# A macaron block of two local-attention layers: output projection and residual per tile, or once per batch over 512 tokens

## The chip, the cores and the metric

One Trainium2 chip, one core. The metric is the device time of one execution of the whole program in microseconds; the runs before are given with their median.

## The reference

The input x has 4 batches of 512 tokens with 128 channels, in fp32. The program computes a half-weighted feed-forward block, an attention block and the half-weighted feed-forward block again:

```
x = x + 0.5 * ffn(layernorm(x))
x = x + attn(layernorm(x))
x = x + 0.5 * ffn(layernorm(x))
```

Each `ffn` is itself two transformer layers with local attention (8 heads of 64, windows of 64 tokens that look back one window):

```
for l in range(2):
    h = shift_token(x)                       # upper half of the channels one token back
    q, k, v = split(h @ wqkv[l])
    q, k = rotary_xpos(l2norm(q) * qs, l2norm(k) * ks)
    o = local_attention(q, k, v)             # [tokens, 512]
    x = x + o @ wo[l]                        # the output projection and residual of this case
    h = (layernorm(shift_token(x)) * g + b) @ w1[l] + b1
    a, g = split(h)                          # 341 channels each
    x = x + (a * gelu(g)) @ w2[l] + b2
```

The program runs this layer four times, twice in each block, over 4 batches of 512 tokens: 16 batch-layers of four tiles of 128 tokens, 64 tiles in all.

## The kernel before, in words

Activations are kept transposed, channels on the 128 partitions and tokens along the free dimension: yT is the layer's input, zT its state after attention. The upper 64 partitions of both are stored one token later, which makes the token shift free. Each engine has its own program, written out by hand; the engines meet through semaphores that count tiles (`num(t)` is 16 L + 4 b + j) or batches.

`layers(block_no)` runs two layers. For each (layer L, batch b, tile j) every engine calls its `step(L, b, j)`, and a step works on five tiles of the pipeline at once (`stages`): t0 is the newest (q, k, v products and norms), t1 the one before (rotation and transposes), t2 (scores, row maximum, softmax), t3 (transposed probabilities, product with v), and t4, four tiles back and so in the batch before (output projection and residual). The MLP of a batch runs in step j = 3 (`mlp_due`), when t4 is that batch's last tile. After the two layers come four steps with nothing new (`live=False`), the drain.

The order of one step on each engine:

- PE (L703): scores of t2 (L607 mask, L620 and L622), `project(t4)` (L655), p's transposes of t3 (L636), q's product of t0 (L578 to L580), in step 3 the mean-centring product (L666), the k and v products, in step 3 the variance product (L671), the q/k transposes of t1 (L597), `pv(t3)` (L651), and in step 3 the MLP's products L686, L693 and L699.
- DVE (L1354): the row maxima (L1252), in step 3 `residual(t4)` (L1274, L1275), `rotate` (L1223), eviction of p (L1267), in step 3 the copy of the centred values (L1282), the rest of the rotation (L1234), in steps 0 to 2 `residual(t4)`, the reciprocal (L1260), sums of squares of t0 (L1197, L1201), a q eviction (L1244), the low part of the next input (L1191), and `normalise` (L1209). In step 3 the MLP's multiplications (L1295) and its result y (L1299, L1301) come last.
- ACT (L1053): softmax (L998), eviction of p (L1008), in step 3 the square for the variance (L1040), squares of t0 (L952), in step 3 the inverse deviation (L1022, L1026), q and k evictions (L979, L987), `o_evict` (L1011, L1016), the heads' inverse norms (L966, L970), the v eviction (L960), in step 3 the MLP's gelu.
- POOL (L1587): the sine part of the rotation (L1564, two instructions), the first part of the rotated q (L1577), the softmax's division (L1583), the high part of the next input (L1550).

`o_ps` is PSUM bank 7. It is used in turn by `pv` (the attention output of a tile, four groups of 128 columns), by `project` (its first 128 columns), by the centring and variance products, and by the third gelu product. `o_evict` copies the output of pv into `oT`, 4 x 128 columns, the right-hand side of the projection: four accumulating matmuls with the four 128x128 blocks of wo. `residual` adds yT and writes the tile's columns of zT in two instructions, one for each half of the partitions. Three waits tie them: `pv` of a tile waits for the residual of the tile before (`z_done`, n), `o_evict` waits for the projection before (`wo_done`, n), and the centring product waits for the residual of the batch's last tile.

## Time and profile before

| | us |
|---|---|
| median of 3 runs | 1103.16 |
| lowest and highest run | 1101.59, 1109.63 |
| the profiled execution | 1108.2 |
| its span, first to last instruction | 1105.6 |
| a steady batch, from one start of L659 in step 0 to the next | 47.7 (262.14 to 309.80) |

Engines are named PE (matmuls), PEld (its weight loads), DVE, ACT, POOL and SP. In a timeline a row is the start in us, the duration in us, engine, line, operation, output and inputs with shapes and a count of merged instructions; square brackets hold the idle time of the engine in front of it and what released it. Durations of matmuls overlap, so the spacing of the starts tells what they cost.

### The profile page before, as it was taken

The page shows a single profiled execution, that of the slowest core. Times are in us where ns is not written, and L with a number is a line of the kernel's source. Part 1 is how long each engine was busy: PE and PEld are TensorE (multiplying, and loading weights), DVE is VectorE, ACT ScalarE, POOL GpSimd, SP SyncE. Part 2 cuts the span into 40 slices and gives each one's busy share as a digit, 9 for nine tenths or more (in the row PEclk, how much of TensorE's full clock was granted, in tenths as well). Part 3 has the DMA queues.
Part 4 walks back from the last instruction along what each step waited for, and adds up shares of the span by engine and source line. Part 5 has one row for each costly group of instructions (what it writes and reads, how often), then busy time and mean ns, then how long its engine had stood idle before and what let it go on. Part 6 is the DMA issues. An engine that isn't in the chain of part 4 may idle for free. (4 is left out here: it accounts for less than half of the span.)

```text
span 1105.6 us, 23922 instructions
## 1 busy us (share of the span) xinstructions
PE 970.3 (88%) x8487; PEld 667.3 (60%) x8487; DVE 814.5 (74%) x1365; ACT 675.4 (61%) x1839; POOL 435.6 (39%) x355
## 2 busy tenths in 40 slices
PE   6778999989999986789999997789999999999966
PEld 3666667676676745245656553676766767676652
DVE  4788879797787873476867754887877978788752
ACT  3457677767766754334655464577677667777742
POOL 3455456354554632210100004573645436364510
PEclk8789999999999998769989899899999999999996
DMA  7001000010100100211202010010101001000110
GB/s 220 21 20 29 20 19 19 20 30 21 30 19 19 28 9 16 81 44 46 71 19 88 3 59 10 20 25 17 27 20 28 20 20 31 19 19 20 28 34 15
DMA packets 30476, 36.06 MB, mean 33 GB/s; under 512 B 5527, under 2 KB 21191, under 8 KB 30407
## 3 DMA queue, kind: packets, MB, share of 16 engines
q1 hardware_dynamic: 28935, 34.62, 12.0%
q8 instruction: 41, 0.67, 0.3%
q10 hardware_dynamic: 1152, 0.52, 0.2%
q14 instruction: 28, 0.23, 0.1%
q0 software_dynamic: 320, 0.01, 0.0%
HBM read 7.68 MB, written 1.05 MB: 8 GB/s over the span
## 5 line engine op out<-in xcount | busy, mean ns | idle before, releaser
L998 ACT ACTIVATE arena<-PS,arena 128x128 f32<-128x128 f32 x512 | 180.3, 378 | 146.4 <-DVE arena L1252 146.4
L1564 POOL TENSOR_TENSOR arena<-arena,sinT 128x512 f32<-128x512 f32 x128 | 187.5, 1486 | 187.3 <-DVE arena L1209 187.3
L1583 POOL TENSOR_TENSOR arena<-arena 128x1024 f32<-128x1024 f32 x64 | 121.4, 1897 | 71.2 <-DVE arena L1260 71.2
L620 PEld LDWEIGHTS PS<-arena 128*64 128x64 f32 x1024 | 112.3, 139 | 44.5 <-issue 40.2
L620 PE MATMUL PS<-arena 128*64 128x128 f32 x1024 | 126.4, 277 | 13.8 <-DVE arena L1244 12.2
L622 PE MATMUL PS<-arena 128*64 128x128 f32 x1024 | 127.7, 279 | 0.0
L1577 POOL TENSOR_TENSOR arena<-arena 128x256 f32<-128x256 f32 x64 | 70.0, 1094 | 145.0 <-DVE arena L1223 141.5
L622 PEld LDWEIGHTS PS<-arena 128*64 128x64 f32 x1024 | 112.2, 139 | 0.0
L998 ACT ACTIVATION_READ_ACCUMULATOR arena<-PS,arena 128x1 f32 x512 | 111.1, 217 | 0.0
L597 PE MATMUL PS<-C,arena 128*128 128x128 f32 x512 | 70.4, 282 | 37.2 <-POOL arena L1577 29.1
L578 PE MATMUL PS<-wqkv_s,h_in 128*128 128x512 f32 x192 | 90.0, 469 | 11.8 <-DVE h_in L1191 8.1
L597 PEld LDWEIGHTS PS<-C,arena 128*128 128x128 f32 x512 | 58.1, 145 | 65.1 <-POOL arena L1577 36.0
L1252 DVE TENSOR_REDUCE arena<-PS 128x4 f32<-128x512 f32 x128 | 84.1, 684 | 13.0 <-PE PS L622 11.6
L1209 DVE TENSOR_TENSOR arena<-PS,arena 128x1024 f32<-128x1024 f32 x64 | 78.3, 1223 | 18.9 <-ACT arena L970 18.8
L1123 ACT ACTIVATE arena<-PS 128x1024 f32<-128x1024 f32 x64 | 65.0, 1024 | 43.8 <-PE PS L816 43.5
L1223 DVE TENSOR_TENSOR arena<-arena,cosT 128x1024 f32<-128x1024 f32 x64 | 88.1, 1376 | 0.7
L800 PE MATMUL PS<-arena 72*128 72x128 bf16 (+3 forms) x256 | 73.9, 332 | 13.1 <-DVE arena L1468 4.1
L1197 DVE TENSOR_REDUCE arena<-arena 128x16 f32<-128x1024 f32 x64 | 76.3, 1192 | 9.4 <-ACT arena L952 9.4
L651 PE MATMUL PS<-arena 128*64 128x64 f32 x2048 | 73.7, 225 | 7.8 <-ACT arena L1008 2.8
L580 PE MATMUL PS<-wqkv_s,h_in 128*128 128x512 f32 x192 | 78.5, 409 | 0.0
L579 PE MATMUL PS<-wq_low,h_in 128*128 128x512 f32 x192 | 78.1, 407 | 0.0
L952 ACT ACTIVATE arena<-PS 128x1024 f32<-128x1024 f32 x64 | 66.9, 1045 | 18.4 <-PE PS L580 17.7
(154 smaller groups left out, 2169.9 us busy)
## 6 DMA issues: line engine op xcount, KB each, us to landing
arena<-arena SPq DMA_DIRECT2D x128, 128.0 KB, 2.3
arena<-nsq SPq DMA_DIRECT2D x72, 128.0 KB
arena<-in_L_ffn_wqkv_dram SPq DMA_DIRECT2D x4, 768.0 KB, 5.8
out_dram<-arena SPq DMA_DIRECT2D x4, 256.0 KB, 2.3
arena<-constants_dram SPq DMA_DIRECT2D x1, 768.0 KB, 6.8
arena<-arena SPq DMA_DIRECT2D x48, 4.0 KB, 1.7
w_s<-in_L_ffn_w_dram SPq DMA_DIRECT2D x1, 682.0 KB, 8.1
arena<-in_L_attn_x_dram ACTq DMA_DIRECT2D x8, 64.0 KB, 3.5
```

Source lines behind the costliest of these rows:

```text
L578: mm(out, hi, w_hi, start=True, stop=False)
L579: mm(out, hi, w_lo, start=False, stop=False)
L580: return mm(out, lo, w_hi, start=False, stop=True)
L597: last = tr(tr_ps[:, i * 128:(i + 1) * 128], qr[:, i * 128:(i + 1) * 128], ident)
L620: mm(o[0:64].rearrange("p (a c) -> p a c", a=2), qz[:, h, 0:64], split, start=False, stop=h % 4 == 3)
L622: last = mm(o[64:128], qz[:, h, 64:128], keys, start=False, stop=h % 4 == 3)
L998: last = A(p_s[:, k, h, :], sc_ps[:, h * 128:(h + 1) * 128], ACT.Exp, bias=nmax[:, k, h:h + 1], accum_out=den[:, k, h:h + 1])
L1209: V.tensor_tensor(qn.rearrange("p (g d) -> p g d", d=DH), qk_ps.rearrange("p (g d) -> p g d", d=DH), rn.rearrange("p (g o) -> p g o", o=1) ...
L1223: V.tensor_tensor(rc.rearrange("p (c h d) -> p c h d", c=2, h=HEADS), qn.rearrange("p (c h d) -> p c h d", c=2, h=HEADS), cosT[:, L % 2, j ...
L1252: V.reduce_max(nmax[:, k, h], PS[:, 3 + half, :].rearrange("p (h n) -> p h n", h=4), AX, negate=True).then_inc(max_done if half else maxlo ...
L1564: last = P.tensor_tensor(rs[:, 512 * c:512 * c + 512].rearrange("p (h a d) -> p h a d", h=HEADS, a=2), swapped, sinT[:, L % 2, j, c, :].re ...
L1583: P.tensor_tensor(p_s[:, k, :, :], p_s[:, k, :, :], rden[:, k, :].rearrange("p (h o) -> p h o", o=1).broadcast_to((128, HEADS, 128)), ALU. ...
```

## The change

The projection is called only in step 3, over the 512 tokens of a batch. `oT` grows from 4 x 128 to 4 x 512 columns, and `o_evict` writes a tile's part into it. The four matmuls of `project` read 512 columns and fill the whole bank; `residual` adds 512 columns in two instructions. `wo_done` and `z_done` count batches, and `pv` waits for the eviction of the tile before in place of its residual. On DVE, `rotate` moves ahead of `residual` in step 3, and steps 0 to 2 have no residual.

```diff
-        oT = carve(4, 128)
+        oT = carve(4, SEQ)
...
                 if not (isinstance(b, int) and n == 0):
-                    pe.wait_ge(z_done, n)
+                    pe.wait_ge(oev_done, n)
...
                 for k in range(4):
-                    last = mm(o_ps[:, 0:128], wo_s[:, L % 2, k, :], oT[:, k, :], start=k == 0, stop=k == 3)
+                    last = mm(o_ps, wo_s[:, L % 2, k, :], oT[:, k, :], start=k == 0, stop=k == 3)
                 last.then_inc(wo_done, 1)
 
             def mlp_centre(t):
...
-                pe.wait_ge(z_done, num(t) + 1)
+                pe.wait_ge(z_done, 4 * L + b + 1)
...
-                if t4 is not None:
+                if mlp_due:
                     project(t4)
...
-                if not isinstance(t[1], int) or n:
-                    act.wait_ge(wo_done, n)
-                A(oT, o_ps.rearrange("p (k n) -> p k n", k=4), ACT.Copy).then_inc(oev_done, 1)
+                nq = 4 * t[0] + t[1]
+                if not isinstance(nq, int) or nq:
+                    act.wait_ge(wo_done, nq)
+                A(oT[:, :, 128 * t[2]:128 * t[2] + 128], o_ps.rearrange("p (k n) -> p k n", k=4),
+                  ACT.Copy).then_inc(oev_done, 1)
...
             def residual(t):
-                (L, b, j), n = t, num(t)
-                dve.wait_ge(wo_done, n + 1)
-                lo, up = slice(128 * j, 128 * j + 128), slice(128 * j + 1, 128 * j + 129)
-                V.tensor_tensor(zT[0:64, b, lo], o_ps[0:64, 0:128], yT[0:64, b, lo], ALU.add)
-                V.tensor_tensor(zT[64:128, b, up], o_ps[64:128, 0:128], yT[64:128, b, up],
+                L, b, _ = t
+                dve.wait_ge(wo_done, 4 * L + b + 1)
+                V.tensor_tensor(zT[0:64, b, 0:SEQ], o_ps[0:64, :], yT[0:64, b, 0:SEQ], ALU.add)
+                V.tensor_tensor(zT[64:128, b, 1:SEQ + 1], o_ps[64:128, :], yT[64:128, b, 1:SEQ + 1],
                                 ALU.add).then_inc(z_done, 1)
...
+                if t1 is not None:
+                    rotate(t1)
                 if mlp_due:
                     residual(t4)
-                if t1 is not None:
-                    rotate(t1)
                 if t3 is not None:
                     pt_evict(t3)
...
-                if t4 is not None and not mlp_due:
-                    residual(t4)
```

PE's row at a step 0, 1 or 2 of the loop over batches, before (L622 is the end of the scores, L659 the projection, L636 p's transposes, L578 to L580 the q product):

```order
L622 MATMUL PS<-arena 64x128
L659 MATMUL PS<-arena,wo_s 128x128 x4
L636 MATMUL PS<-C,arena 128x128 x8
L563 REGISTER_ALU
L578 MATMUL PS<-wqkv_s,h_in 128x512
```

The same place on PE in the changed kernel, where nothing stands between the scores and p's transposes:

```order
L622 MATMUL PS<-arena 64x128
L636 MATMUL PS<-C,arena 128x128 x8
L563 REGISTER_ALU
L578 MATMUL PS<-wqkv_s,h_in 128x512
L579 MATMUL PS<-wq_low,h_in 128x512
```

And the start of its step 3, with the one projection of the batch:

```order
L622 MATMUL PS<-arena 64x128
L659 MATMUL PS<-arena,wo_s 128x512 x4
L636 MATMUL PS<-C,arena 128x128 x8
L563 REGISTER_ALU
L578 MATMUL PS<-wqkv_s,h_in 128x512
```

The narrow projection is gone from steps 0 to 2; in step 3 one of 512 columns stands in its place, ahead of the same work.

DVE's row at step 3 before, from the row maxima to the reciprocal:

```order
L1252 TENSOR_REDUCE arena<-PS 128x4 x2
L1274 TENSOR_TENSOR zT<-PS,yT 64x128
L1275 TENSOR_TENSOR zT<-PS,yT 64x128
L1223 TENSOR_TENSOR arena<-arena,cosT 128x1024
L1267 COPY arena<-PS 128x512
L1282 COPY hc<-PS 128x512
L1234 TENSOR_TENSOR arena<-arena 128x768
L1260 RECIPROCAL arena<-arena 128x8
```

And after (the lines are one or two further down: L1225 is the rotation, L1275 and L1276 the residual, L1269 the eviction of p, L1283 the centred copy):

```order
L1254 TENSOR_REDUCE arena<-PS 128x4 x2
L1225 TENSOR_TENSOR arena<-arena,cosT 128x1024
L1275 TENSOR_TENSOR zT<-PS,yT 64x512
L1276 TENSOR_TENSOR zT<-PS,yT 64x512
L1269 COPY arena<-PS 128x512
L1283 COPY hc<-PS 128x512
L1236 TENSOR_TENSOR arena<-arena 128x768
L1262 RECIPROCAL arena<-arena 128x8
```

The rotation has moved ahead of the residual, and the residual has four times the columns.

## Rows read from the trace of the kernel before

**Rows 1.** The page, part 1: busy us of each engine, share of the span, instructions.
```profile
PE 970.3 (88%) x8487; PEld 667.3 (60%) x8487; DVE 814.5 (74%) x1365; ACT 675.4 (61%) x1839; POOL 435.6 (39%) x355
```
**Rows 2.** Groups by shape: count, busy us and mean ns, idle before.
```profile
L1307 DVE TENSOR_TENSOR yT<-PS,rstd 64x512 f32<-64x512 f32 x8 | 5.4, 678 | 0.5 <-ACT rstd L1026 0.3
```
**Rows 3.** Timeline of PE, steps 0 to 2 of a steady batch.
```profile
262.14 1.16 PE L659 MATMUL PS<-arena,wo_s 128*128 128x128 f32 x8
...
266.29 1.07 PE L597 MATMUL PS<-C,arena 128*128 128x128 f32 x8
...
271.31 1.16 PE L659 MATMUL PS<-arena,wo_s 128*128 128x128 f32 x8
...
276.25 1.06 PE L597 MATMUL PS<-C,arena 128*128 128x128 f32 x8 [0.86 <-POOL arena L1577]
...
290.76 1.16 PE L659 MATMUL PS<-arena,wo_s 128*128 128x128 f32 x8
```
**Rows 4.** Timelines of DVE, ACT and POOL, end of step 0 and step 1.
```profile
266.99 1.22 DVE L1197 TENSOR_REDUCE arena<-arena 128x16 f32<-128x1024 f32 x1 [0.40 <-ACT arena L952]
...
275.36 0.27 DVE L1274 TENSOR_TENSOR zT<-PS,yT 64x128 f32 x1
...
277.29 0.89 DVE L1201 TENSOR_SCALAR arena<-arena 128x16 f32<-128x16 f32 x1
...
279.44 1.22 DVE L1209 TENSOR_TENSOR arena<-PS,arena 128x1024 f32<-128x1024 f32 x1 [0.35 <-ACT arena L970]
...
277.36 0.59 ACT L979 ACTIVATE arena<-PS 64x512 f32<-64x512 f32 x1 [1.58 <-PE PS L597]
...
279.19 0.22 ACT L970 ACTIVATE arena<-arena 128x16 f32<-128x16 f32 x1
...
270.79 3.60 POOL L1564 TENSOR_TENSOR arena<-arena,sinT 128x512 f32<-128x512 f32 x2 [1.99 <-DVE arena L1209]
274.52 1.50 POOL L1577 TENSOR_TENSOR arena<-arena 128x256 f32<-128x256 f32 x1
276.25 1.90 POOL L1583 TENSOR_TENSOR arena<-arena 128x1024 f32<-128x1024 f32 x1 [0.24 <-DVE arena L1260]
```
**Rows 5.** Timelines of PE and DVE, step 3 of the same batch.
```profile
291.76 1.04 PE L636 MATMUL PS<-C,arena 128*128 128x128 f32 x8
...
293.35 1.02 PE L666 MATMUL PS<-zT,C 128*128 x2
...
296.10 1.12 PE L671 MATMUL PS<-nsq,C 128*128 128x512 f32 x2 [0.36 <-ACT nsq L1040]
...
299.52 2.83 PE L686 MATMUL PS<-hn,w_s 128*114 128x512 f32 x6
...
304.76 2.77 PE L699 MATMUL PS<-arena,w_s 114*128 114x512 f32 x6
...
309.80 1.16 PE L659 MATMUL PS<-arena,wo_s 128*128 128x128 f32 x8
...
292.08 0.28 DVE L1274 TENSOR_TENSOR zT<-PS,yT 64x128 f32 x1 [0.50 <-PE PS L659]
...
294.70 0.68 DVE L1282 COPY hc<-PS 128x512 f32<-128x512 f32 x1
```
**Rows 6.** Timeline of DVE, first batch of the second layer.
```profile
223.87 2.28 DVE L1223 TENSOR_TENSOR arena<-arena,cosT 128x1024 f32<-128x1024 f32 x1
```
**Rows 7.** Timeline of PE, the two drains.
```profile
429.16 1.15 PE L651 MATMUL PS<-arena 128*64 128x64 f32 x32 [1.37 <-DVE zT L1275]
...
438.94 1.13 PE L659 MATMUL PS<-arena,wo_s 128*128 128x128 f32 x8 [0.73 <-issue]
...
440.82 1.12 PE L666 MATMUL PS<-zT,C 128*128 128x512 f32 x2 [0.76 <-DVE zT L1275]
...
1076.66 2.08 PE L659 MATMUL PS<-arena,wo_s 128*128 128x128 f32 x8 [1.17 <-ACT arena L1140]
```

## The prediction

> **What bounds the kernel now.** Start with the busy shares of the whole span: PE 88%, DVE 74%, ACT 61%, POOL 39% [rows 1]. It looks like a kernel bound by PE, but that is an average over steps with different limits, so the next view is the timeline of PE over one batch, and then that of the other engines in the same stretch. Call the four steps of a batch 0, 1, 2 and 3; the MLP runs in step 3. In steady state a batch takes 47.7 us, and I count from one start of the projection (L659) to the next: step 0 is 262.14 to 271.31, 9.2 us; steps 1 and 2 together end at 290.76, 19.4 us; step 3 ends at 309.80, 19.0 us [rows 3, 5]. There are 16 batch-layers in all, 14 of them in this steady form and two in the drains, where the pipeline empties at the end of each block.
>
> Steps 1 and 2 are not bound by PE. Its transposes L597 wait 0.86 us for POOL's L1577 [rows 3]. The ring that sets the step is seen in the rows of the other engines [rows 4]: POOL rotates for 3.60 us (L1564, two instructions) from 270.79, then L1577 takes 1.50, PE transposes, ACT evicts from 277.36 and ends with the inverse norm L970 at 279.41, and DVE's L1209 starts at 279.44, having waited 0.35 us for it; when L1209 ends, POOL starts again. Neither a projection nor a residual stands in that ring. DVE's residual (L1274 at 275.36) lies beside it.
>
> Step 0 shows no wait on PE in front of the transposes at 266.29 [rows 3], but it isn't set by PE either: DVE waits 0.40 us for ACT's squares before L1197 at 266.99 [rows 4], and ACT reaches the squares only after its softmax, which waited for the MLP's last result.
>
> Step 3 is bound by PE. From the projection at 290.76 to the end of the last MLP product PE has hardly a gap: centre at 293.35, variance at 296.10 with 0.36 us of wait, then the MLP's products L686, L693 and L699 from 299.52 to 307.5 [rows 5]. What is added to PE here is added to the batch.
>
> **The change part by part.** (1) The projection's work on PE. Each fp32 matmul is two passes in the trace. Before, four matmuls of 128 columns are eight passes: 290.76 to 291.76, so 1.00 us, 0.125 a pass [rows 3, 5]. After, four matmuls of 512 columns are eight passes once a batch. Of such passes the MLP has twelve (L686 and L693) between 299.52 and 304.76: 5.24 / 12 = 0.437 us each [rows 5], so 8 x 0.437 = 3.5 us. Per batch PE has 4 x 1.0 = 4.0 us before and 3.5 after. The work falls by 0.5 us, but 3 x 1.0 leaves steps 0 to 2, and 2.5 us enters step 3.
>
> (2) The residual. Before: 0.28 us (L1274) and a twin as long in each step [rows 4, 5]. After: two instructions of 64x512; the nearest row is L1307, 64x512 out of PSUM, 678 ns [rows 2]: 1.4 us, in step 3 alone. So DVE loses 0.57 us in steps 0 to 2 and gains 0.8 in step 3.
>
> (3) Step 3 in order. Before, the first half of the residual starts 0.32 us after the following instruction of PE does (292.08 against 291.76). After: the projection is through issue at 290.76 + 3.5 = 294.26, residual 294.58 to 295.97. PE reaches centre 2.5 us later than now, at 295.85, so the longer residual is nearly hidden by p's transposes and q's product: centre at 296.0, +2.65. DVE's copy L1282 now starts at 294.70 because DVE is busy until then; after, it starts when centre is through (1.02 us), 297.1 to 297.8; ACT's square takes it to 298.5 and variance starts at 298.55, against 296.10: +2.45. Behind it all follows variance. Take +2.5 us. The rotation L1223, moved ahead of the residual, runs while DVE would only wait for the projection; without that place it would stand in the chain with 1.2 us.
>
> (4) What the narrow steps give back. In steps 1 and 2 PE waits for POOL as long as it is freed: nothing. DVE's L1201 lasts 0.89 us and ends at 278.18, when POOL's L1583 does (276.25 + 1.90 = 278.15) [rows 4]; L1583 starts when POOL is free (276.02) and DVE's reciprocal is there, and the reciprocal stands behind the residual. Without the residual L1583 starts at most 0.23 us earlier. In step 1 the ring through ACT swallows it, and DVE waits longer for L970. In step 2 it lets the scores of step 3 start about 0.2 us earlier, and in step 0 the same stall is shortened by about 0.2. I take -0.4 per batch. The bound above is nothing; the bound below is one whole projection, 1.0 us, won in step 0, the step without a wait on PE, on top of these 0.4. I stay near the upper one, because the row of L1197 shows step 0 waiting for ACT.
>
> The first batch of each block's second layer has a second form: there DVE's L1223 takes 2.28 us (223.87) instead of 1.2 [rows 6], and POOL isn't stretched. In that form the residual is in front of the chain over the reciprocal, so two steps in each of these two batches give 0.5 us: -2 us in all. Two forms fit a rule of the Trainium skill (SBUF — State Buffer, Who interferes with whom): a DVE instruction with two SBUF inputs contends with a GpSimd read of SBUF, and whoever issues first holds the other up. After the change it applies in step 3 as well, where L1223 now falls into the sine products; both ends of that are hidden by the wait for the projection.
>
> (5) The drains. In the first, pv (L651, 429.16) waits 1.37 us for the residual [rows 7]; with neither projection nor residual in front it comes 1.5 us earlier. The last projection starts at 438.94 and centre follows at 440.82, 1.9 us; after, 3.5 + 0.3 + 1.4 = 5.2, so +3.3, net +1.8. In the last drain the eight narrow passes take 2.08 us at half clock (1076.66, against 1.16) [rows 5, 7]. Wide ones take 7.0 if it stays so, and 5.2 if the clock comes back half way: +2.4 to +4.2 net. Together I take +5.
>
> (6) PV waits for ACT's eviction instead of the residual: that eviction was always done before. The eviction into a strided oT has the same number of elements: 0. No DMA is added or moved.
>
> Sum: 14 x (2.5 - 0.4) = 29.4, -2 for the second form, +5 for the drains: +32.4 us. The profiled execution took 1108.2 (span 1105.6) and would take 1141; the median of the runs is 5.0 lower, so the forecast is 1103.2 + 32.4 = 1136.
>
> The Trainium skill (TensorE: Matmul & The Clock Gate, Back-to-back issue gap) has another price: N / 2.4 GHz + 2.5 ns, about 216 ns for 512 columns. By it the projection would take 1.7 us, step 3 would grow by some 0.7 instead of 2.5, and the whole would be near no change. The rows of this kernel's own fp32 passes have twice that at the full clock, and I go by them.
>
> **Rivals.** A. The narrow steps are bound by PE and DVE after all, as 88% suggests. Then each gives 1.0 + 0.57, so a batch changes by 2.5 - 4.7 = -2.2: 14 x -2.2 + 5 = -26, 1077 us. It decides if PE's wait in front of L597 stays at 0.9 us instead of growing to 1.9. The POOL ring speaks against it.
> B. Only step 0 gives its projection back: 14 x (2.1 - 1.0) - 2 + 5 = +18, 1122 us. For it: no wait on PE there. Against it: L1197 waits for ACT.
> C. A narrow pass is held by its weight load and not by its columns, and a wide pass costs the same 0.125 us or little more. Then step 3 gains nothing on PE, the longer residual is hidden but for some 0.2, and with -0.4: 14 x -0.2 = -3, so 1100; with passes of 0.2 us PE gets 0.6 more, 14 x 0.2 = +3, so 1106. Against it: 0.437 for the MLP's passes, which load new weights each as well.
> D. PE's longer waits in steps 0 to 2 bring its clock to half at the projection: +3.5 per batch, 14 x 3.5 = +49 more, 1185 us. For it: 2.08 in the last drain, behind a wait [rows 7]. Against it: in steady state the trace has full clock with waits of 0.86.
>
> **How the numbers follow.** Forecast 0.77, A 0.03, B 0.10, C 0.06, D 0.04. The range leaves out A, C, D and takes in B: from 1117 (B with the drains at the low end) to 1150 (nothing given back, 14 x 0.4 = 6 more, with both drains at their upper ends, and a us per layer for a changed order of who holds whom on DVE and POOL). A measurement of this kernel can tell about 1% from no change. Faster by over 1%: A, 0.03. Within 1%: C and a little of B, 0.07. Slower by over 1%: 0.90.
>
> **What would show it.** In the profile after: L659 eight passes of 512 columns in 3.5 us; from projection to projection 50 us or so a batch against 47.7; centre 5.2 us after the projection instead of 2.6; PE's wait for L1577 in steps 1 and 2 near 1.9 us; L1209 in step 0 at nearly the same distance from the end of the MLP. The forecast is wrong if the wide passes are spaced under 0.3 us, or if steps 0 to 2 together get shorter by more than a microsecond.

## The result, and the profile after

| | before | after |
|---|---|---|
| median of 4 runs, us | 1106.39 | 1154.54 |
| lowest and highest run, us | 1101.59, 1111.45 | 1151.99, 1156.98 |
| span of the profiled execution, us | 1105.6 | 1151.7 |

The ratio is 1.0423 with a 95% interval from 1.0377 to 1.0468: the changed kernel is slower, by 48 us in the medians and 46 us in the profiled spans. The forecast was +32.4 us, 1136 us, with a range up to 1150. The sign was right, the loss is half as large again. Ratios here and below compare fast runs alone, which leaves out single slow ones of the kernel before and three of the ten of the experiment with the order on DVE (1119 us and more), while medians and lowest and highest take in all.

The experiments were run in several sessions, each with the kernel before beside them, whose median lies between 1103 and 1107 us. Between experiments compare the ratios, not the medians. A profile is one execution.

The page of the changed kernel, part 1, answers to [rows 1] (busy us, share of the span, instructions):

```profile
PE 978.3 (85%) x8103; PEld 640.5 (56%) x8103; DVE 793.1 (69%) x1269; ACT 676.7 (59%) x1839; POOL 455.5 (40%) x355
```

There are 384 fewer instructions on PE (48 narrow projections of eight), and yet PE is busy 8 us longer than before. If the passes kept their price, the 64 narrow projections and the 16 wide ones should take 0.5 us a batch less. Something on PE became dearer. The timeline of PE over one steady batch shows what; it answers to [rows 3, 5]:

```profile
151.07 3.70 PE L659 MATMUL PS<-arena,wo_s 128*128 128x512 f32 x8
154.61 1.04 PE L636 MATMUL PS<-C,arena 128*128 128x128 f32 x8
...
156.61 1.12 PE L666 MATMUL PS<-zT,C 128*128 x2 [0.25 <-DVE zT L1276]
...
159.18 1.13 PE L671 MATMUL PS<-nsq,C 128*128 128x512 f32 x2
...
177.01 1.06 PE L597 MATMUL PS<-C,arena 128*128 128x128 f32 x8 [0.98 <-ACT arena L1008]
...
186.89 1.94 PE L597 MATMUL PS<-C,arena 128*128 128x128 f32 x8 [2.00 <-POOL arena L1576]
188.76 1.84 PE L651 MATMUL PS<-arena 128*64 128x64 f32 x32
...
198.12 1.09 PE L597 MATMUL PS<-C,arena 128*128 128x128 f32 x8 [1.99 <-POOL arena L1576]
199.14 1.15 PE L651 MATMUL PS<-arena 128*64 128x64 f32 x32
...
202.66 3.70 PE L659 MATMUL PS<-arena,wo_s 128*128 128x512 f32 x8
```

What to see, from the top. The wide projection runs from 151.07 to the start of p's transposes at 154.61: 3.54 us, 0.44 a pass. Centre follows 5.54 us after it (2.59 before), with 0.25 us of wait for the residual, and variance 8.11 us after it (5.34 before): up to there step 3 has grown by some 2.8 us. In steps 1 and 2 PE waits 2.00 and 1.99 us for POOL's L1576, where it waited 0.86 us for L1577: the removed projection has turned into waiting. The batch takes 202.66 - 151.07 = 51.6 us.

The surprise is at 186.89. After one of the waits the same eight transposes take 1.94 us instead of 1.06, and pv takes 1.84 instead of 1.15. A batch later in the same trace shows them as they were; its projections start at 356.76 and 406.73, 49.97 us apart:

```profile
392.49 1.06 PE L597 MATMUL PS<-C,arena 128*128 128x128 f32 x8 [1.92 <-POOL arena L1576]
393.49 1.15 PE L651 MATMUL PS<-arena 128*64 128x64 f32 x32
...
402.19 1.09 PE L597 MATMUL PS<-C,arena 128*128 128x128 f32 x8 [2.00 <-POOL arena L1576]
```

The windows of the trace give the granted clock of both stretches (window, its length, busy us and instructions of PE, PEld, DVE, ACT and POOL, granted clock of PE, share of DMA, GB/s), and that of the two steady stretches of the program:

```profile
186.89:190.50 3.61, 3.61 (x40) 3.23 (x40) 2.49 (x4) 1.19 (x2) 1.84 (x2) 0.53 0.00 0
392.49:394.60 2.11, 2.11 (x41) 1.88 (x42) 2.08 (x3) 0.98 (x2) 1.86 (x2) 1.00 0.00 0
95.00:425.00 330.00, 295.45 (x2520) 198.95 (x2520) 243.72 (x339) 218.62 (x662) 169.57 (x131) 0.97 0.10 21
740.00:1090.00 350.00, 311.35 (x2698) 211.75 (x2697) 259.60 (x362) 232.45 (x714) 179.05 (x138) 0.97 0.10 22
```

From 186.89 on PE's clock is at its lower level of 1.2 GHz (0.53 on average over the stretch) and then back at 2.4. In the two stretches I count 12 such falls, each at the transposes or at pv behind a wait of 1.92 to 2.13 us. Ten lie in the twelve steady batches (the second to the seventh of each block's eight), all in step 1 or 2 and five in each; the two others (743.73 and 763.34) lie in the first batch of the second block. The same stretches of the kernel before have a granted clock of 1.00 and no fall:

```profile
87.00:401.00 314.00, 292.25 (x2734) 211.66 (x2728) 258.13 (x386) 223.78 (x684) 165.38 (x136) 1.00 0.11 23
740.00:1047.00 307.00, 286.15 (x2669) 207.15 (x2668) 251.20 (x379) 219.44 (x667) 158.03 (x130) 1.00 0.10 23
```

A fall costs 1.2 to 1.6 us of the batch: 51.5 us with it and 50.0 without.

DVE in step 3, to be read beside the order of the changed kernel:

```profile
152.09 1.31 DVE L1225 TENSOR_TENSOR arena<-arena,cosT 128x1024 f32<-128x1024 f32 x1
155.07 0.68 DVE L1275 TENSOR_TENSOR zT<-PS,yT 64x512 f32 x1 [1.67 <-PE PS L659]
155.77 0.69 DVE L1276 TENSOR_TENSOR zT<-PS,yT 64x512 f32 x1
...
157.76 0.69 DVE L1283 COPY hc<-PS 128x512 f32<-128x512 f32 x1 [0.58 <-PE PS L666]
```

The rotation lies inside DVE's wait for the projection, the residual takes 1.4 us as worked out, and the centred copy now waits for centre where it found it ready before [rows 5].

The last drain, which answers to [rows 7]:

```profile
1122.28 5.31 PE L659 MATMUL PS<-arena,wo_s 128*128 128x512 f32 x8 [1.18 <-ACT arena L1142]
...
1129.08 1.12 PE L666 MATMUL PS<-zT,C 128*128 128x512 f32 x2 [1.49 <-DVE zT L1276]
```

The wide projection starts at the lower clock and ends at the higher one: 5.3 us.

**The account.** The starts of the MLP's last product (L699), batch by batch, divide the program. Before they stand at 113.6 (first batch), 401.17 (seventh), 453.89 (eighth, in the drain), and 761.14, 1047.66 and 1095.39 in the second block; after at 116.31, 424.59, 477.13, 785.98, 1092.31 and 1141.89.

| stretch | change, us |
|---|---|
| up to the first batch of block 1 | +2.7 |
| six batches of block 1 | +20.7 |
| drain of block 1 | -0.2 |
| the middle and the first batch of block 2 | +1.6 |
| six batches of block 2 | +19.8 |
| last drain | +1.9 |

So twelve steady batches carry 40.5 of 46.5 us: 3.4 each. The forecast had 2.1 for each, less 2 for the second form. The middle holds the attention block, which no kernel here changes, beside the one first batch. From the eighth start of that last product to the ninth it takes 307.25 us before, 308.85 after and 301.9 to 308.3 in the other experiments, so the +1.6 is no more than its own scatter.

### The profile page after: what moved, and what is told of

Read it like the earlier page. It is cut to its first block and busy times, and to the rows that moved or that the text cites. A ratio compares the mean times of both kernels' runs of the same rounds, so it can differ in the third digit from the quotient of the medians.

```text
span 1151.7 us, 22983 instructions
## 1 busy us (share of the span) xinstructions
PE 978.3 (85%) x8103; PEld 640.5 (56%) x8103; DVE 793.1 (69%) x1269; ACT 676.7 (59%) x1839; POOL 455.5 (40%) x355
## 3 DMA queue, kind: packets, MB, share of 16 engines
q10 hardware_dynamic: 1152, 0.52, 0.2%
## 5 line engine op out<-in xcount | busy, mean ns | idle before, releaser
L1563 POOL TENSOR_TENSOR arena<-arena,sinT 128x512 f32<-128x512 f32 x128 | 205.1, 1623 | 220.1 <-DVE arena L1211 220.1
L597 PE MATMUL PS<-C,arena 128*128 128x128 f32 x512 | 76.8, 299 | 80.2 <-POOL arena L1576 63.2
L620 PEld LDWEIGHTS PS<-arena 128*64 128x64 f32 x1024 | 113.1, 140 | 36.4 <-issue 32.1
L620 PE MATMUL PS<-arena 128*64 128x128 f32 x1024 | 128.2, 280 | 4.5 <-DVE arena L1246 3.0
L622 PE MATMUL PS<-arena 128*64 128x128 f32 x1024 | 128.6, 280 | 0.0
L1576 POOL TENSOR_TENSOR arena<-arena 128x256 f32<-128x256 f32 x64 | 73.6, 1150 | 125.9 <-DVE arena L1225 119.9
L597 PEld LDWEIGHTS PS<-C,arena 128*128 128x128 f32 x512 | 62.3, 152 | 108.4 <-POOL arena L1576 55.2
L622 PEld LDWEIGHTS PS<-arena 128*64 128x64 f32 x1024 | 113.0, 140 | 0.0
L578 PE MATMUL PS<-wqkv_s,h_in 128*128 128x512 f32 x192 | 90.0, 469 | 12.8 <-DVE h_in L1193 9.1
L651 PE MATMUL PS<-arena 128*64 128x64 f32 x2048 | 84.7, 244 | 8.6 <-ACT arena L1008 6.3
L1125 ACT ACTIVATE arena<-PS 128x1024 f32<-128x1024 f32 x64 | 64.9, 1023 | 43.3 <-PE PS L816 43.0
L651 PEld LDWEIGHTS PS<-arena 128*64 128x64 f32 x2048 | 75.7, 156 | 21.9 <-issue 14.4
L1225 DVE TENSOR_TENSOR arena<-arena,cosT 128x1024 f32<-128x1024 f32 x64 | 83.9, 1311 | 0.2
L979 ACT ACTIVATE arena<-PS 64x512 f32<-64x512 f32 x64 | 37.9, 593 | 70.2 <-PE PS L597 69.8
L580 PE MATMUL PS<-wqkv_s,h_in 128*128 128x512 f32 x192 | 78.9, 411 | 0.0
```

The source lines that it names most:

```text
L578: mm(out, hi, w_hi, start=True, stop=False)
L580: return mm(out, lo, w_hi, start=False, stop=True)
L597: last = tr(tr_ps[:, i * 128:(i + 1) * 128], qr[:, i * 128:(i + 1) * 128], ident)
L620: mm(o[0:64].rearrange("p (a c) -> p a c", a=2), qz[:, h, 0:64], split, start=False, stop=h % 4 == 3)
L622: last = mm(o[64:128], qz[:, h, 64:128], keys, start=False, stop=h % 4 == 3)
L651: last = mm(o_ps[r:r + 64, c:c + 64], val[:, h * 64:(h + 1) * 64], pT[:, h, 64 * w:64 * w + 64], start=True, stop=True)
```

## The experiments

Two theories go into the first four kernels. The first: the loss is the 2.1 us a batch of the forecast, and another 1.3 us a batch is PE's clock, which falls because steps 0 to 2 now leave PE waiting longer. The rival: nothing but more work in step 3, whose wide passes and long residual were priced too low. "Per batch" below is the difference of medians over the 14 batches that aren't in a drain.

**Filling the gaps.** The changed kernel, and in steps 0 to 2 PE does the old narrow projection again, into columns that nobody reads before they are overwritten. No engine waits for it. It adds three times 1.0 us of work to PE in every batch.

```diff
+            def filler(t):
+                L, n = t[0], num(t)
+                pe.wait_ge(oev_done, n + 1)
+                for k in range(4):
+                    mm(o_ps[:, 0:128], wo_s[:, L % 2, k, :], oT[:, k, 128 * t[2]:128 * t[2] + 128],
+                       start=k == 0, stop=k == 3)
...
                     project(t4)
+                elif t4 is not None:
+                    filler(t4)
```

> The changed kernel with the four narrow matmuls of the old projection put back on PE in steps 0 to 2 as pure filler (into the same 128 columns of bank 7, read by nobody); the wide projection and residual stay. Theory 'clock': what my forecast missed is PE's clock, which falls to half for some 3.5 us once in most batches of the changed kernel (granted clock 0.53 at 186.9 to 190.5), because PE now stands idle 2.0 us twice a batch. The filler takes the idle time away, the clock stays up, and the time falls by about 1.3 us in each of some 11 batches: 1154.5 - 15 = about 1138, ratio to before 1.03, although PE does 42 us more work. Theory 'waits': the missing part comes from the changed waits and order; then the filler changes nothing or adds to it, 1154 to 1160, ratio 1.043 to 1.05.

Measured: 1137.07 us, ratio 1.030 (1.021 to 1.039). Its four runs lie between 1132 and 1146, those of the changed kernel between 1152 and 1157: more work for PE, and 17 us less time. The two intervals touch (1.0377 is the lower end of the changed kernel's), so the weight lies on the traces, batch by batch. The timeline of PE in this kernel, steps 1 to 3 of a batch (the filler has line L666 here):

```profile
328.18 1.16 PE L666 MATMUL PS<-arena,wo_s 128*128 128x128 f32 x8
...
333.28 1.06 PE L597 MATMUL PS<-C,arena 128*128 128x128 f32 x8 [1.00 <-POOL arena L1585]
334.27 1.15 PE L651 MATMUL PS<-arena 128*64 128x64 f32 x32
...
337.79 1.16 PE L666 MATMUL PS<-arena,wo_s 128*128 128x128 f32 x8
...
342.97 1.09 PE L597 MATMUL PS<-C,arena 128*128 128x128 f32 x8 [1.09 <-POOL arena L1585]
...
347.50 3.70 PE L659 MATMUL PS<-arena,wo_s 128*128 128x512 f32 x8
```

And its windows over the steady stretches:

```profile
95.00:425.00 330.00, 308.85 (x2659) 210.69 (x2657) 248.44 (x346) 218.51 (x661) 167.86 (x130) 1.00 0.10 21
740.00:1090.00 350.00, 327.60 (x2876) 227.89 (x2871) 265.79 (x370) 234.39 (x723) 178.41 (x137) 1.00 0.10 22
```

The wait for POOL is back to 1.0 us, the clock at 1.00, and the steady batch takes 50.0 us, as the batch without a fall in the changed kernel does. The twelve steady batches take 25.9 us more than before, not 40.5: the clock is worth 14.6 us there, 1.5 for each of the ten falls. The gain sits in the ten batches that had a fall (1.2 to 1.6 us each); the two without one take the same in both kernels, to 0.02 us (51.25 and 51.23, 49.97 and 49.96). That leaves +2.2 us a batch, near the forecast's 2.1. The theory holds, and the rival falls: step 3 is the same in both kernels.

**The order on DVE alone.** The kernel before, with only the rotation moved ahead of the residual in step 3.

```diff
-                if mlp_due:
-                    residual(t4)
                 if t1 is not None:
                     rotate(t1)
+                if mlp_due:
+                    residual(t4)
```

> The kernel before with one edit: in step 3 DVE's rotation stands ahead of the residual. Theory: it only fills the wait for the narrow projection (0.50 us); the residual comes 1.0 us later, and centre follows at 293.35 + at most 0.7. So 0 to +0.7 us a batch, 0 to +10 us, ratio 1.00 to 1.009. Rival: the move alone costs the half of the loss, because the rotation in the sine products holds POOL or DVE up: ratio 1.02.

Measured: 1112.74 us over 10 runs, ratio 1.0068 (1.0024 to 1.0112). This lies in the expected 1.00 to 1.009 and excludes the rival's 1.02. Its runs spread from 1102 to 1125 us, and the profiled one, at 1102, shows centre 2.70 us after the projection against 2.59. That reaches no further: a steady batch takes 47.6 us (47.7 before). Only the two batches with the long rotation [rows 6] grow, from 48.2 to 49.2, as the rotation of their step 3 now takes 2.29 us too. So the swap costs little, and the trace explains only 1.7 us of it (575.8 us for the twelve steady batches against 574.1).

**More work for PE, in step 3 and outside it.** The kernel before, with the narrow projection computed twice (the second time over the same columns), in step 3 alone and then in steps 0 to 2 alone.

```diff
-                for k in range(4):
+                for k in 2 * list(range(4)) if t[2] == 3 else range(4):
```

> The kernel before with the narrow projection of step 3 computed twice (1.0 us more on PE, same values). Theory: step 3 is bound by PE, so each of 16 batch-layers gets 1.0 us longer: +16 us, ratio 1.0145. Rival, step 3 has slack elsewhere: under +5 us, ratio under 1.005.

> The kernel before with the narrow projection of steps 0 to 2 computed twice (3.0 us more on PE a batch). Theory: steps 1 and 2 have 0.9 us of wait for POOL, so 1.0 more costs 0.1 to 0.2 in each; step 0 has no wait on PE, and its extra microsecond delays ACT's evictions by up to 1.0: +0.8 to +1.4 a batch, +13 to +22 us, ratio 1.012 to 1.02. Rival, the narrow steps are bound by PE as the 88% suggests: +3.0 a batch, +48 us, ratio 1.043.

The second kernel has `t[2] < 3` in the same place. In step 3 the time rises to 1121.4 us, ratio 1.0125 (1.0039 to 1.021): 14.1 us, 1.0 a batch. PE's timeline of that kernel:

```profile
294.58 2.05 PE L659 MATMUL PS<-arena,wo_s 128*128 128x128 f32 x16
296.46 1.04 PE L636 MATMUL PS<-C,arena 128*128 128x128 f32 x8
...
298.04 1.02 PE L666 MATMUL PS<-zT,C 128*128 x2
```

The doubled projection takes 1.88 us instead of 1.00, and centre comes 3.46 us after its start instead of 2.59. Here variance comes 6.10 us after the projection's start (300.68) instead of 5.34, and three of the twelve steady batches grow by 0.75 us, from 47.7 to 48.4: most of the added 0.9 us of PE reaches the end, so step 3 is bound by PE. The other nine batches take 49.1 to 50.4 us, and each has two rotations of 2.3 us in steps 1 and 2, such as that at 324.25, where the kernel before has them in two batches only [rows 6]. So a part of the 1.0 a batch is this second form, which came with the added work, and not PE's own time. In steps 0 to 2 the kernel takes 1125.94 us, ratio 1.0171 (1.0089 to 1.0254): 18.7 us, 1.3 a batch for some 2.7 us of added work. These steps are not bound by PE as they stand, or it would be 2.7, though a second helping of PE work doesn't go free either. On DVE the trace shows what it costs:

```profile
277.09 2.28 DVE L1223 TENSOR_TENSOR arena<-arena,cosT 128x1024 f32<-128x1024 f32 x1
```

The rotation takes 2.28 us in steps 1 and 2 of all twelve steady batches. The two steps take 10.1 us each (276.38 to 286.47 and 286.47 to 296.57), exactly as long as in the kernel before where the rotation has this length (223.15 to 233.24 and 233.24 to 243.34), although PE does 0.9 us more in each. So PE's work hasn't lengthened these steps by its own time; what they pay is DVE's rotation behind POOL's sine product. For step 0, which grows from 9.2 to 10.0 us, this isn't the reason: its rotation keeps its 1.22 us.

**Dividing the projection.** If step 3 pays for PE and steps 1 and 2 don't, the projection may be divided: 384 columns in step 2, 128 in step 3, with the residual of each part. PE has work in the wait of step 2, and step 3 is as short as before.

```diff
+        PARTS = {2: (0, 384), 3: (384, 512)}
...
+                lo, up = PARTS[t[2]]
                 for k in range(4):
-                    last = mm(o_ps, wo_s[:, L % 2, k, :], oT[:, k, :], start=k == 0, stop=k == 3)
+                    last = mm(o_ps[:, 0:up - lo], wo_s[:, L % 2, k, :], oT[:, k, lo:up], start=k == 0, stop=k == 3)
...
-                if mlp_due:
+                if t4 is not None and j in PARTS:
                     project(t4)
```

> The changed kernel, but the batch is projected in two parts: the first three tiles (384 columns) in step 2, the last one (128 columns) in step 3, each with its residual. Theory: the cost of the wide projection is a matter of its step. Step 3 is then as in the kernel before; step 2 gets 8 x 0.33 = 2.6 us in place of 1.0, of which 0.94 goes into the wait for POOL: +0.7 a batch. With the clock up: +10 us, ratio 1.01; where the freed steps 0 and 1 let the clock fall: +1.3 more in some batches, ratio up to 1.02. Rival 'width': wide passes or the batch-wide oT cost time as such, wherever they stand: ratio 1.03 or more.

Measured: 1152.72 us, ratio 1.0457 (1.0397 to 1.0517). A clear miss, no better than the changed kernel. By its number it is the rival 'width' (1.03 or more), but the trace shows three other reasons. Ten falls of the clock are still there in the twelve steady batches: step 1 has no projection, its wait is 1.92 us, and the transposes behind it take 1.55. Step 2 takes 11.3 us (292.56 to 303.87), where it took 9.9 before the change (280.89 to 290.76). And in step 3 centre waits. PE's timeline of the last two:

```profile
303.87 1.16 PE L667 MATMUL PS<-arena,wo_s 128*128 128x128 f32 x8
...
307.52 1.12 PE L674 MATMUL PS<-zT,C 128*128 x2 [0.92 <-DVE zT L1285]
...
337.87 1.55 PE L601 MATMUL PS<-C,arena 128*128 128x128 f32 x8 [1.92 <-POOL arena L1587]
```

What centre waits for is on DVE:

```profile
304.58 2.28 DVE L1233 TENSOR_TENSOR arena<-arena,cosT 128x1024 f32<-128x1024 f32 x1
306.79 0.27 DVE L1284 TENSOR_TENSOR zT<-PS,yT 64x128 f32 x1
```

and the reason for its length on POOL:

```profile
303.28 2.50 POOL L1574 TENSOR_TENSOR arena<-arena,sinT 128x512 f32<-128x512 f32 x2 [1.93 <-DVE arena L1219]
```

The rotation is issued while POOL's second sine product runs (the second half of the pair, about 304.53 to 305.78) and takes 2.28 us, with POOL unstretched at 2.50. In the changed kernel it takes 1.31 (152.09) and POOL's pair is stretched to 3.48:

```profile
151.05 3.48 POOL L1563 TENSOR_TENSOR arena<-arena,sinT 128x512 f32<-128x512 f32 x2 [2.49 <-DVE arena L1211]
```

That is the rule of the Trainium skill (SBUF — State Buffer, Who interferes with whom) that whoever issues first holds the other up, and the trace agrees with both forms, 2.28 with 2.50 and 1.31 with 3.48. Here the residual is queued behind it, and the projection is too short to hide it: the swap of rotation and residual belongs to the wide projection alone.

**Three parts.** 256 columns in step 1, 128 in step 2, 128 in step 3, so that no step but step 0 is without PE work.

```diff
-        PARTS = {2: (0, 384), 3: (384, 512)}
+        PARTS = {1: (0, 256), 2: (256, 384), 3: (384, 512)}
```

> The same with three parts: 256 columns in step 1, 128 in step 2, 128 in step 3. PE has 1.75 us in step 1 in place of 1.0, under its wait of 0.86; step 0 loses projection and residual. Theory: step 3 as before, 0 to -0.4 us a batch: 0 to -6 us, ratio 0.995 to 1.0, no fall of the clock in the steady batches. Rival 'width': as above, ratio 1.01 or more. Should it come out under 1.0 beyond its interval, it beats both kernels.

Measured: 1131.51 us over 6 runs, ratio 1.0232 (1.0186 to 1.0277), a miss against the expected 0.995 to 1.0. The clock doesn't fall any more in the steady batches, and 21 us are won over the two parts, but the kernel before isn't reached. Step 3 has the same delay behind the rotation, and step 2 the rotation of 2.28 us as well (336.16); it takes 10.1 us (335.45 to 345.54) where the filled kernel takes 9.7. Step 1 takes 10.64 us (324.81 to 335.45) where the same step of the filled kernel takes 9.61 (328.18 to 337.79), although PE still waits in it. The timeline of PE:

```profile
324.81 1.99 PE L667 MATMUL PS<-arena,wo_s 128*128 128x256 f32 x8
326.64 1.04 PE L640 MATMUL PS<-C,arena 128*128 128x128 f32 x8
...
330.12 1.06 PE L601 MATMUL PS<-C,arena 128*128 128x128 f32 x8 [0.34 <-DVE arena L1244]
```

and of DVE:

```profile
327.71 0.69 DVE L1277 COPY arena<-PS 128x512 f32<-128x512 f32 x1 [0.82 <-PE PS L640]
328.32 1.40 DVE L1244 TENSOR_TENSOR arena<-arena 128x768 f32<-128x768 f32 x1
```

PE's wait stands at its transposes, but the projection stands at the head of the step. It delays p's transposes, for which DVE now waits 0.82 us at L1277, then the rest of the rotation (L1244, 1.40 us here and 0.96 in the filled kernel), for which PE's transposes wait. A wait further down in an engine's row is no free room for work further up.

**The order in step 3 again, two ways.** First the three parts with the residual ahead of the rotation in step 3, as it was before the change:

```diff
-                if t1 is not None:
-                    rotate(t1)
                 if mlp_due:
                     residual(t4)
+                if t1 is not None:
+                    rotate(t1)
```

> The three-part version (256, 128, 128 columns in steps 1, 2, 3) with DVE's residual ahead of the rotation in step 3, as in the kernel before. In the three-part version the centring product stood 3.6 us behind the narrow projection instead of 2.6, waiting 0.92 us for a residual that stood behind a rotation of 2.28 us. Theory: that is the rotation's place; undone, each batch gets 0.9 us back, 1131.5 - 13 = 1119, ratio 1.012, and what is left (+0.6 to +1.0 a batch) is step 1, where the 0.75 us of extra projection delay the squares. Rival: what costs is the 256-wide part, and the order is worth nothing: 1.023.

Measured: 1118.86 us, ratio 1.0106 (1.0042 to 1.017), as expected: the 12.7 us that it wins are 0.9 a batch, and in the traces the steady batch falls from 49.7 to 48.7 us. Centre comes 2.56 us after the projection:

```profile
342.86 1.16 PE L667 MATMUL PS<-arena,wo_s 128*128 128x128 f32 x8
...
345.42 1.02 PE L674 MATMUL PS<-zT,C 128*128 x2
```

Then the same swap in the filled kernel, where the projection is wide:

> The changed kernel with the filler in steps 0 to 2 (the first experiment) and DVE's rotation behind the residual in step 3 again. Theory: the rotation then stands between the residual and the copy of the centred values, which comes about 0.8 us later than the centring product allows: +0.7 a batch against the first experiment, 1137 + 10 = 1147, ratio 1.039. Rival: the order doesn't matter, 1.03.

Measured: 1143.62 us, ratio 1.0394 (1.0328 to 1.0459), above the filled kernel's 1.030 (1.021 to 1.039). The intervals overlap, but the steady batches of the traces go the same way: 50.5 us against 50.0, near the +0.7 expected. Here the residual doesn't wait behind the rotation, but the rotation stands between it and the centred copy, so that variance waits:

```profile
355.47 1.12 PE L673 MATMUL PS<-zT,C 128*128 x2
...
358.62 1.12 PE L678 MATMUL PS<-nsq,C 128*128 128x512 f32 x2 [0.65 <-ACT nsq L1051]
```

With a wide projection the rotation belongs ahead of the residual. With a narrow one it belongs behind it where, as in the divided kernels, it would meet POOL's sine product and take 2.28 us; in the kernel before, where it mostly doesn't, the order is worth little.

**The width of the passes by itself.** The filled kernel, with 128 columns instead of 512 in the projection of step 3. This leaves out three quarters of the projection; the residual keeps its 512 columns.

```diff
-                    last = mm(o_ps, wo_s[:, L % 2, k, :], oT[:, k, :], start=k == 0, stop=k == 3)
+                    last = mm(o_ps[:, 0:128], wo_s[:, L % 2, k, :], oT[:, k, 384:512], start=k == 0, stop=k == 3)
```

> The changed kernel with the filler, and the projection of step 3 cut to its last 128 columns (the other 384 columns of the residual then take what bank 7 holds: three quarters of the projection are left out). Only the width of the matmuls in step 3 differs from the first experiment. Theory: that width is what is left of the loss once the clock is up: -2.3 to -2.5 us a batch, 1137 - 34 = 1103, ratio 0.995 to 1.0. Rival: the longer residual and the removed residuals of steps 0 to 2 have a share: ratio 1.01 or more (or under 0.985).

Measured: 1111.52 us over 10 runs, ratio 1.0062 (1.0035 to 1.009), between the two expectations. The steady batch takes 48.3 us: the passes' width is worth 1.6 us (19.4 us over the twelve steady batches), and 0.7 over the kernel before remain. PE's timeline shows where:

```profile
339.93 1.16 PE L659 MATMUL PS<-arena,wo_s 128*128 128x128 f32 x8
...
343.71 1.12 PE L673 MATMUL PS<-zT,C 128*128 x2 [1.04 <-DVE zT L1285]
```

Centre waits 1.04 us for the residual of 512 columns, which a short projection can't hide. So the terms don't simply add: PE's 2.5 us cover 1 us of DVE's, and what both cost together is +2.3.

**Which step's filler keeps the clock.** The filled kernel with the filler in step 2 alone, in step 0 alone, and in steps 1 and 2 (`j == 2`, `j == 0`, `j in (1, 2)`).

```diff
-                elif t4 is not None:
+                elif t4 is not None and j == 2:
```

> The changed kernel with the filler in step 2 alone (1.0 us of narrow matmuls a batch in place of 3.0). Theory 'clock': the falls come in or just behind steps 1 and 2, where two waits of 2.0 us follow each other; busy again in step 2, PE keeps its clock in most batches: 1137 to 1142, ratio 1.03 to 1.034. If the waits of steps 0 and 1 are enough for a fall, the time stays at 1150 to 1155.

> The changed kernel with the filler in step 0 alone. Theory 'clock': the two waits of 2.0 us in steps 1 and 2 stay, and with them the falls: 1149 to 1155, ratio 1.04 or more, although PE gets the same extra work as with the filler in step 2. Rival 'work': it is PE's total work that counts and not where it stands; then both fillers give the same time.

> The changed kernel with the filler in steps 1 and 2 (not in step 0). With the filler in one step alone falls of the clock remained (1148 and 1150 us). Theory 'clock': steps 1 and 2 are the ones with two waits of 2.0 us; with both halved no fall is left in the steady batches, and the time is that of the filler in all three steps, 1137 (1133 to 1141), ratio 1.03. If step 0 has a share of its own in the falls, some stay: 1143 or more.

| filler in | median, us | ratio (interval) | falls in the twelve steady batches | these batches, us |
|---|---|---|---|---|
| none (the changed kernel) | 1154.54 | 1.0423 (1.0377 to 1.0468) | 10 | 614.6 |
| step 0 | 1150.17 | 1.0409 (1.0318 to 1.0501) | 10 | 612.8 |
| step 2 | 1148.22 | 1.0367 (1.0302 to 1.0433) | 7 | 607.5 |
| steps 1 and 2 | 1143.21 | 1.037 (1.0321 to 1.0419) | 0 | 600.2 |
| steps 0, 1 and 2 | 1137.07 | 1.030 (1.021 to 1.039) | 0 | 600.0 |

PE's timeline with the filler in step 2, at the transposes of step 1:

```profile
338.14 1.83 PE L597 MATMUL PS<-C,arena 128*128 128x128 f32 x8 [1.93 <-POOL arena L1585]
```

Step 2 alone was expected to do nearly what all three do (1137 to 1142 us), and didn't. But its seven falls all stand behind the unfilled wait of step 1, as in this row, while the changed kernel has five in step 1 and five in step 2, and the filler in step 0 six and four. Filling step 2 has taken away the falls of step 2 and no others.

The times alone don't show this: the ratios of step 0 and of step 2 overlap widely, so by them the rival, that PE's total work counts and not its place, still stands. What speaks against it is the place of the falls in one trace of each kernel. The fillers of two steps also hold twice the work of one, and two steps other than 1 and 2 were not tried, nor was step 1 alone.

With steps 1 and 2 filled there is no fall in the steady batches, and they take what they take with all three filled (300.7 and 299.4 us for six batches, against 300.7 and 299.4). One fall is left in the first batch of the second block, in its step 0, which this kernel leaves unfilled:

```profile
739.56 1.51 PE L597 MATMUL PS<-C,arena 128*128 128x128 f32 x8 [2.12 <-POOL arena L1585]
```

The expected time, 1133 to 1141 us and 1.03, was missed all the same. The 6 us between these two kernels lie outside the steady batches, 3.1 in the middle and 2.5 in the last drain, which is the scatter of these parts, and the intervals of the ratios overlap.

## Why the prediction was right or wrong

**Right: step 3 is bound by PE, and the wide pass costs by its columns.** 0.437 us a pass was forecast, 0.44 measured; twice the projection in step 3 costs 0.75 of its 0.9 us in the batches whose other steps stay as they were. With that rival C falls. The Trainium skill (TensorE: Matmul & The Clock Gate, Back-to-back issue gap) has about 216 ns for 512 columns; the fp32 passes of this projection are spaced 3.54 / 8 = 0.44 us apart at the full clock, so the measurement decides, and the near no change that would follow from the page is excluded by 1.0423.

**Right, with small errors: centre and variance.** Centre was forecast 5.2 us after the projection's start and comes at 5.54; the residual starts 4.00 us after it (155.07), where 3.82 was worked out. Variance was to come 2.45 us later relative to the projection and does so by 2.8, and the MLP's last product comes 2.6 us later (356.76 to 373.34 against 290.76 to 304.76). The net of a batch without a fall is +2.3 (49.97 against 47.7), where 2.5 - 0.4 = 2.1 was forecast.

**Right: steps 1 and 2 give nothing back.** PE's wait for POOL grows from 0.86 to 2.0 us, and rival A falls with it. Of the 0.4 us a batch that was to come from the missing residuals 0.3 is seen, all of it between the transposes of step 2 and the projection (4.54 us, 402.19 to 406.73, against 4.81). Step 0 doesn't give its projection back either: PE waits 0.98 us there for ACT (177.01), as long as the projection that has gone. The filled kernel's batch, with all three narrow projections, takes the same 50.0 us as the changed kernel's without a fall, so none of the three was worth anything there. Rival B falls too.

**Wrong: part (4), "In steps 1 and 2 PE waits for POOL as long as it is freed: nothing".** This is the step that failed: the longer wait was priced as nothing. It brings ten falls of PE's clock in the twelve steady batches, 1.5 us each, 14.6 us in all; the whole forecast is short by 46.5 - 32.4 = 14.1 us in the profiled executions. The mechanism stood among the rivals as D and got a chance of 0.04, with its place and price off: it falls on the transposes and pv of steps 1 and 2 and not on the wide projection, which would have cost 3.5 us a batch. "Against it: in steady state the trace has full clock with waits of 0.86" was true and no argument, as the change itself makes these waits 2 us. The last drain's 2.08 [rows 7], behind a wait of 1.17, stood there in D's favour and was given too little weight. The Trainium skill (TensorE: Matmul & The Clock Gate, Part 1) says it as "the default state is throttled, and activity releases the throttle"; here 0.53 behind waits of 2.0 us and 1.00 with 1.0 us of them filled agree, though not every wait of 2.0 us brought a fall.

**Wrong in size: part (5), the drains, +5.** Measured is +1.7. The first drain's centre comes 5.2 us after its projection, as forecast, but q's product, L754, which ran at the lower clock before (2.07 us, at 432.97), takes 1.12, and the stretch from there to the projection is 2.4 us shorter (3.61 against 5.97). In the last drain the projection takes 5.3 us, in the middle of 7.0 and the full clock, and centre and variance, 2.08 and 2.07 us before, take 1.12 and 1.13 behind it. With the filler the two drains take 4.4 and 0.5 us more than before, +4.9 in all, which is the forecast's size. So the term was 3.3 us too large for the changed kernel. In the profiled executions the granted clock of its drains is higher than before (0.90 and 0.86 against 0.87 and 0.82), and the filled kernel's, at 0.82 and 0.89, brings the loss back in the first. No run holds the clock of the drains still, so this cause is read from single traces.

**Small: the second form.** The batches with the long rotation were to win 2 us in all from the missing residual; steps 1 and 2 there take 9.7 us instead of 10.1, 1.6 us over the four. The size is right and the reason is another: the long form itself is gone, the rotation takes 1.32 us there (233.99 and 243.69) instead of 2.28.

**Right by luck: the first batches.** The first batch of each block, two of the fourteen, adds +2.7 and +1.6 us, where 2.1 each was forecast. They hold three falls of the clock (85.3, 743.73 and 763.34) that the forecast doesn't have, and the second figure takes in the middle's scatter; with the filler, without these falls, the two come to +1.1 and -2.0.

The miss by terms, measured less forecast: 25.9 against 23.2 (12 x 2.1 - 2) for twelve batches with the clock held, +2.7; the clock in them, +14.6; the two first batches, 4.3 against 4.2, +0.1; the drains, 1.7 against 5, -3.3. Together +14.1 us, the whole miss.

The range's ends don't follow from its own terms either. B with the drains at 1.8 + 2.4 gives about 1121 us and not 1117. Nothing given back, both drains at their upper ends and a us for each of the four layers give about 1146 and not 1150. The measured 1154.5 lies above both.

## What to carry to other kernels

Work moved from steps where an engine waits into the step that it bounds cost its whole time there and won next to nothing elsewhere. Price PE's longer waits too: where removing work from a step lengthens its wait, check the granted clock behind it, because PE idle off the critical path can come back as slower passes on it. And a wait in the middle of a step isn't room at its head: work ahead of what feeds another engine's chain delays that chain before PE ever reaches its wait. Added work can cost by what it shifts as well as by its own length: with 0.9 us more of PE in steps 1 and 2 DVE's rotation fell behind POOL's product, and the steps took the time of that.

## What the runs showed of the hardware

- Adding 48 us of useless matmuls (3 us in each of 16 batches) made the program 17 us faster in the medians. 14.6 us of it lie in the twelve steady batches, where the granted clock is 1.00 instead of 0.97.
- PE's clock fell to the lower level in ten of twelve batches behind waits of only 1.9 to 2.0 us, in a loop where PE is busy nearly 90% of the time; with waits of 1.0 to 1.1 us in steps 1 and 2 it didn't fall once in the steady batches. Not every wait of 2.0 us brought a fall: in the batch of 392.49 neither of two did. What decides between them stays open.
- The same DVE rotation takes 1.2 to 1.3 us or 2.28 by when it is issued against POOL's sine products: 1.04 us after the pair began it took 1.31 (152.09 and 151.05), 1.30 us after it took 2.28 (304.58 and 303.28). A quarter of a microsecond in the order is worth 1 us.
